# Half-size expert blocks, a second routing round and a reordered setup in an attention and expert kernel

**Profiler page.** One profiled execution on the slowest core, in us unless ns is written; L12 is line 12 of the kernel. 1 busy time (PEld: TensorE's weight loads), 2 busy tenths in 40 slices (PEclk: granted clock), 3 DMA queues, 4 the chain that ended last, 5 costly groups with the idle time before them and its releaser, 6 DMA issues.

```text
span 648.6 us, 10088 instructions
## 1 busy us (share of the span) xinstructions
PE 545.3 (84%) x3344; PEld 331.9 (51%) x3344; DVE 359.8 (55%) x986; ACT 268.3 (41%) x614; POOL 196.6 (30%) x239
## 2 busy tenths in 40 slices
PE   4998859999999999868998998998540899999980
PEld 2553425555555555436776776676430455555540
DVE  3574797767668644277778777777451221222210
ACT  2826631232223212168988677776300222222220
POOL 1002403322332221153355545542705022221221
PEclk9988979999999999979999899897855799999996
DMA  8997723223124000310533123313504244545425
GB/s 319 422 287 296 255 85 114 67 80 130 50 81 146 1 1 0 132 43 14 191 101 113 55 59 113 105 54 103 175 14 122 66 72 93 84 84 98 78 37 133
DMA packets 32553, 72.53 MB, mean 112 GB/s; under 512 B 4032, under 2 KB 19424, under 8 KB 30452
## 3 DMA queue, kind: packets, MB, share of 16 engines
q1 hardware_dynamic: 28088, 63.27, 29.5%
q0 software_dynamic: 4416, 8.63, 8.2%
HBM read 46.20 MB, written 27.33 MB: 113 GB/s over the span
## 4 chain that ended last, share of the span: by engine, by line
PE 54%; DVE 19%; DMA 8%; issue 6%; POOL 5%; SPq 3%; ACT 2%; POOLq 0%; DVEq 0%; ACTq 0%
PE ps L834 10%; PE ps L1143 8%; PE ps L1129 8%; PE ps L828 6%; DMA XR<-in_x 4%; PE ps L913 4%; PE ps L896 4%; PE ps L972 3%; DVE sN L1478 3%; PE ps L1075 2%; POOL slots_in L537 2%; PE ps L985 2%; PE ps L964 2%; ACT hTe L797 1%; POOL g L499 1%
## 5 line engine op out<-in xcount | busy, mean ns | idle before, releaser
L828 PE MATMUL ps<-CT,wkS 128*128 128x364 f32 x224 | 76.8, 493 | 11.8 <-DMA wkS<-in_wk 9.4
L744 ACT ACTIVATE pE<-sN,nmx 100x361 f32<-100x361 f32 x128 | 77.8, 608 | 7.7 <-DVE nmx L1478 7.7
L834 PE MATMUL ps<-wvS,CT 128*121 128x512 f32 x168 | 78.8, 618 | 0.0
L1478 DVE CUSTOM_DVE_ANT_0 sN<-ps,maskS 100x361 f32<-100x361 f32 x128 | 61.9, 531 | 11.6 <-PE ps L964 5.8
L608 POOL DMA_INDIRECT sums_out<-yb,backI x20 | 31.1, 1554 | 109.7 <-ACT yb L807 105.7
L828 PEld LDWEIGHTS ps<-CT,wkS 128*128 128x128 f32 x224 | 43.4, 198 | 37.7 <-issue 14.0
L972 PE MATMUL ps<-ident,pE 100*121 100x100 f32 x384 | 61.0, 287 | 1.4 <-ACT pT L735 1.1
L1143 PE MATMUL ps<-VS,hTe 118*128 x120 | 56.7, 609 | 5.5 <-ACT hTe L797 5.5
L972 PEld LDWEIGHTS ps<-ident,pE 100*121 100x121 f32 x384 | 49.6, 192 | 21.2 <-issue 19.9
L1603 DVE TENSOR_TENSOR hb<-ps,b1B 128x352 f32<-128x352 f32 x20 | 10.5, 525 | 88.3 <-PE ps L1129 88.3
L735 ACT COPY pT<-ps 121x300 f32<-121x300 f32 x128 | 51.7, 405 | 17.2 <-PE ps L972 17.0
(11 more groups left out here) (251 smaller groups left out, 951.3 us busy)
## 6 DMA issues: line engine op xcount, KB each, us to landing
slots_in<-zeros SPq DMA_DIRECT2D x8, 1848.0 KB, 8.2
VS<-in_w SPq DMA_DIRECT2D x6, 1024.0 KB, 14.4
CT<-in_ew SPq DMA_DIRECT2D x8, 704.0 KB
VS<-in_ew SPq DMA_DIRECT2D x8, 672.0 KB
xin<-slots_in SPq DMA_DIRECT2D x20, 264.0 KB, 2.8
CT<-in_ctxT SPq DMA_DIRECT2D x7, 728.0 KB, 19.9
ahead<-in_w SPq DMA_DIRECT2D x2, 1024.0 KB, 14.9
sums_out<-XR SPq DMA_DIRECT2D x8, 200.0 KB
```

The lines of the kernel that those rows point to most:

```text
L744: act.activation(pE[0:S, q, 0:T], sN[0:S, q, 0:T], ACT.Exp, scale=-1.0, bias=nmx[0:S, h_:h_ + 1], accum_out=sums[0:S, j, h_:h_ + 1]).then_ ...
L828: mm = pe.matmul(ps[:, at, 0:TP], wkS[:, k, m * P:(m + 1) * P], ctx(b)[:, k * TP:(k + 1) * TP], start=(k == 0), stop=(k == KC - 1))
L834: mm = pe.matmul(ps[0:TC, at, :], ctx(b)[:, k * TP + c * TC:k * TP + (c + 1) * TC], wvS[:, k, :], start=(k == 0), stop=(k == KC - 1))
L1478: dve.tensor_tensor_reduce(out=sN[0:S, q, 0:T], in0=ps[0:S, q, 0:T], in1=maskS[0:S, j, 0:T], scale=-1.0, scalar=3.4e38, op0=ALU.add, op1=A ...
```

**Timings so far.**

| what | before |
|---|---|
| time, median of 3 runs | 655.86 us (654.63 to 660.86) |
| profiled execution: time, span | 650.6 us, 648.6 us |
| busy: TensorE, VectorE, ScalarE, GpSimd | 84%, 55%, 41%, 30% |
| TensorE busy in 40-60, 60-80, 80-100 us | 17.84, 16.80, 12.52 us |
| TensorE busy and granted clock in 490-500, 500-510, 520-540 us | 0.00 at 0.50, 5.72 at 0.51, 19.13 at 1.00 |
| VectorE, one addition of the bias `hb` (L1603), 128x352 | 525 ns |
| VectorE, one copy `xT` out of PSUM (L1589), 128x512 | 692 ns |
| VectorE, one pass over 128x2048 f32 in SBUF (L1202) | 1218 ns |
| VectorE, token columns of a block (L1593, L1594, L1595) | 145, 204, 214 ns |
| last accumulating scatter done; end of the span | 635.73 us; 648.6 us |

**Computes.**

```python
# B, S, D = 8, 100, 512 tokens; context 8 x 361 x 512
x = x + _L0_xattn_ref(_layernorm(x), ctx, ...)   # summary row per batch, layernorm
x = x + _L0_ffn_ref(_layernorm(x), w1, w2, g)    # ternary weights, 8-bit rows, gelu
x = x + _L1_xattn_ref(_layernorm(x), ctx, ...)   # 16 heads, softmax over 361
x = x + _L1_ffn_ref(_layernorm(x), ...)          # 8 experts, top 2, H = 352:
    top_scores, top_idx = top_k(x @ gate_w.T + gate_b + bias, 2)
    gates = softmax(top_scores)
    out = sum over the 2 experts of gates * (silu(x @ w1[e].T + b1[e]) @ w2[e].T + b2[e])
```

**Change tried.** Expert blocks become 64 rows; a step takes two of them, each half with its own expert. The products of the halves go to partitions 0 to 63 and 64 to 127 of one PSUM bank, alternating. The second half's weights are first copied by VectorE to the fixed tiles `w1B` and `w2B`. As a step can now hold both rows of a token, the share of a token's second expert goes to a second region of `sums_out`; the two regions are read, added and stored at the end. Batches 4 and 5 are routed before 6 and 7; TensorE gets filling products. In the setup the tokens are loaded before `wout`, the first rows use `h` and not the buffer that holds the summary row, the statistics of later rows move into the loop, and ScalarE takes over one pass of the rounding.

```diff
+BR = P // 2
+NBLK = (B * S * TOPK + E * (BR - 1)) // BR
+STEPS = NBLK // 2
+FIRST, THEN = 4, 6
+FILL, FILL_LONG = 6, 10
@@ loads, setup
             sp.dma_start(winS, win).then_inc(sem("win_in"), 16)
+            for rows in S_PARTS:
+                sp.dma_start(XR[rows], x[rows]).then_inc(sem("x_rows_in"), 16)
             sp.dma_start(woutS, wout).then_inc(sem("wout_in"), 16)
-            for rows in S_PARTS:
-                sp.dma_start(XR[rows], x[rows]).then_inc(sem("x_rows_in"), 16)
...
+            sp.wait_ge(sem("summ_ready"), 1)
+            sp.dma_start(summ_dram, summ).then_inc(sem("scratch_out"), 16)
             for c in range(2):
                 sp.wait_ge(sem("pe_once"), c + 2)
                 sp.dma_start(stage(1, c + 2), w2[c + 2]).then_inc(sem(f"ahead_in{c}"), 16)
-            sp.wait_ge(sem("summ_ready"), 1)
-            sp.dma_start(summ_dram, summ).then_inc(sem("scratch_out"), 16)
@@ rows(b), VectorE
+                xq_ = xq[0:S] if b else h[0:S, 0:D]
-                if not b:
-                    dve.wait_ge(sem("scratch_out"), 16)
-            ffn_rows(0, lambda: row_stats(1, 4))
+            ffn_rows(0, lambda: row_stats(2, 3))
             w_scale(1)
             first_scale(0)
-            row_stats(4, B)
-            dve.wait_ge(sem("rs_all"), 2)
@@ body(b) of phase A, VectorE
                     first_scale(b + 1)
+                    if b < B - 3:
+                        row_stats(b + 3, b + 4)
@@ routing, VectorE
+            pick_best(0, FIRST, THEN)
+            pick_second(FIRST, THEN)
             finish5(B - 1)
...
             take_logits(B - 2, 1)
+            make_shares(FIRST, THEN, 2)
+            make_slots(FIRST, THEN, 3, 2)
             take_logits(B - 1, 2)
-            pick_best(0, FIRST, B)
-            pick_second(FIRST, B)
-            last_totals()
-            make_shares(FIRST, B, 2)
-            make_slots(FIRST, B, 3, 2)
+            pick_best(0, THEN, B)
+            pick_second(THEN, B)
+            dve.wait_ge(sem("hot"), 2)
+            more_totals(THEN, B)
+            make_shares(THEN, B, 3)
+            make_slots(THEN, B, 5, 3)
@@ GpSimd
-            send(FIRST, B, 2)
+            send(FIRST, THEN, 2)
+            send(THEN, B, 3)
@@ TensorE, after the attention
+            def fill(products):
+                for i in range(products):
+                    pe.matmul(ps[:, 6, KC * S:512], ident[:, :], ident[:, 0:512 - KC * S], start=True, stop=True)
...
             logits(B - 3, 0)
+            fill(FILL)
...
             logits(B - 2, 1)
+            fill(FILL)
+            more_places(FIRST, THEN, 3, 2)
             turn_z(B - 1, 2)
             logits(B - 1, 2)
-            last_places()
+            fill(FILL)
+            more_places(THEN, B, 5, 3)
+            last_counts()
             pe.wait_ge(sem("experts_in"), 48 * E)
+            hold_clock(FILL_LONG)
@@ step(s, j, u), TensorE
                     for k in range(KC):
-                        mm = pe.matmul(ps[:, 2 + j, 0:EH], xT[:, j, k, :], CT[:, e, k * EH:(k + 1) * EH],
-                                       start=(k == 0), stop=(k == KC - 1))
+                        for w, rows in zip((CT[:, e, k * EH:(k + 1) * EH], w1B[:, j, k * EH:(k + 1) * EH]), halves):
+                            mm = pe.matmul(ps[rows, 2 + j, 0:EH], xT[:, j, k, rows], w,
+                                           start=(k == 0), stop=(k == KC - 1))
...
                     for c in range(3):
-                        mm = pe.matmul(ps[:, 7 - j, :], hTe[0:EC, 1 - j, c, :], vs(e)[0:EC, c * D:(c + 1) * D],
-                                       start=(c == 0), stop=(c == 2))
+                        for w, rows in zip((vs(e)[0:EC, c * D:(c + 1) * D], w2B[0:EC, 1 - j, c * D:(c + 1) * D]), halves):
+                            mm = pe.matmul(ps[rows, 7 - j, :], hTe[0:EC, 1 - j, c, rows], w,
+                                           start=(c == 0), stop=(c == 2))
@@ copy_x and step, VectorE
-                dve.tensor_copy(xT[:, j].rearrange("p k s -> p (k s)"), ps[:, j, :]).then_inc(sem("xT"), 1)
+                dve.tensor_copy(xT[:, j].rearrange("p k s -> p (k s)"), ps[:, j, :])
+                e = block_expert(mybir.EngineType.DVE, s, 1)
+                if s > 1:
+                    dve.wait_ge(sem("h_mm"), s - 1)
+                dve.tensor_copy(w1B[:, j], CT[:, e, 0:KC * EH]).then_inc(sem("xT"), 1)
...
-                    e = block_expert(mybir.EngineType.DVE, s)
-                    take_x(s, j, e)
+                    es = [block_expert(mybir.EngineType.DVE, s, half) for half in range(2)]
+                    for half, rows in enumerate(halves):
+                        take_x(s, j, es[half], rows, half)
+                    if s > 1:
+                        dve.wait_ge(sem("y_mm"), s - 1)
+                    dve.tensor_copy(w2B[0:EC, j], vs(es[1])[0:EC, 0:3 * D])
                     alone(dve, ("h_mm", s + 1))
-                    dve.tensor_tensor(hb[:, j], ps[:, 2 + j, 0:EH], b1B[:, e, :], ALU.add).then_inc(sem("h_biased"), 1)
+                    for half, rows in enumerate(halves):
+                        ins = dve.tensor_tensor(hb[rows, j], ps[rows, 2 + j, 0:EH], b1B[rows, es[half], :], ALU.add)
+                    ins.then_inc(sem("h_biased"), 1)
@@ the end, SyncE (70% of the columns, then 30%) and VectorE
-            sp.dma_start(out.rearrange("b s d -> (b s) d"), sums_out[0:B * S]).then_inc(sem("x_kept"), 16)
+            for i, at in enumerate(lin_parts):
+                sp.dma_start(x_lin[:, at], linear(sums_out[0:B * S])[:, at]).then_inc(sem(f"x_in{i}"), 16)
+                sp.dma_start(s_lin[:, at], linear(sums_out[SECOND:SECOND + B * S])[:, at]).then_inc(sem(f"x_in{i}"), 16)
+            for i, at in enumerate(lin_parts):
+                sp.wait_ge(sem("x_taken"), STEPS + i + 1)
+                sp.dma_start(linear(out.rearrange("b s d -> (b s) d"))[:, at], x_lin[:, at]).then_inc(sem("x_kept"), 16)
...
+                dve.tensor_tensor(x_lin[:, at], x_lin[:, at], s_lin[:, at], ALU.add).then_inc(sem("x_taken"), 1)
```

More of the change, by code:

```diff
@@ L35 @@
 TOPK = 2
-NBLK = (B * S * TOPK + E * (P - 1)) // P
+BR = P // 2
+NBLK = (B * S * TOPK + E * (BR - 1)) // BR
+STEPS = NBLK // 2
 ZW = D + E + 8
 C_TOK = D + E
-RB = B * S // P + 1
-FIRST = 4
+RB = -(-B * S // BR)
+SECOND = B * S + P
+LIN = B * S * D // P
+LIN_CUT = LIN * 7 // 10
+FIRST, THEN = 4, 6
+FILL, FILL_LONG = 6, 10
 LN_EPS, RMS_EPS = 1e-5, 1e-6
@@ L70, in block_kernel @@
         summ_dram = nc.dram_tensor("summary_rows", [B, D], F32, kind="Internal").ap()
-        slots_in = nc.dram_tensor("slots_in", [(E * RB + 1) * P, ZW], F32, kind="Internal").ap()
-        sums_out = nc.dram_tensor("sums_out", [B * S + P, D], F32, kind="Internal").ap()
+        slots_in = nc.dram_tensor("slots_in", [(E * RB + 1) * BR, ZW], F32, kind="Internal").ap()
+        sums_out = nc.dram_tensor("sums_out", [SECOND + B * S, D], F32, kind="Internal").ap()
         swo_dram = nc.dram_tensor("wo_scales", [D], F32, kind="Internal").ap()
@@ L162, in block_kernel @@
         need, own = sb(rr, "need", [P, 6, E]), sb(rr, "own", [1, E])
-        blk_e, blk_p, blk_q, blk_no = (sb(rr, n_, [1, NBLK, E]) for n_ in ("blk_e", "blk_p", "blk_q", "blk_no"))
         blk_f = sb(rr, "blk_f", [1, 4, NBLK])
@@ L198, in block_kernel @@
         xin, xT = sb(cc, "xin", [P, 2, ZW]), sb(cc, "xT", [P, 2, KC, P])
-        vacant = sb(cc, "vacant", [P, NBLK])
-        share, backI = sb(cc, "share", [P, NBLK]), sb(cc, "backI", [P, NBLK], I32)
+        vacant = sb(cc, "vacant", [P, STEPS])
+        share, backI = sb(cc, "share", [P, STEPS]), sb(cc, "backI", [P, STEPS], I32)
         hb, hs, hTe = sb(cc, "hb", [P, 2, EH]), sb(cc, "hs", [P, 2, EHP]), sb(cc, "hTe", [P, 2, 3, P])
         yb = sb(cc, "yb", [P, 2, D])
+        w1B, w2B = sb(cc, "w1B", [P, 2, KC * EH]), sb(cc, "w2B", [P, 2, 3 * D])
+        blk_e, blk_p, blk_q, blk_no = (sb(cc, n_, [1, NBLK, E]) for n_ in ("blk_e", "blk_p", "blk_q", "blk_no"))
         cc.close()
@@ L250, in blocks @@
         def blocks(body):
-            for s in range(NBLK + 1):
+            for s in range(STEPS + 1):
                 body(s, s % 2, s // 2)
@@ L258, in within, with block_expert @@
         def within(s, ahead):
-            return s + ahead < NBLK
-        def block_expert(engine, s):
-            return nc.values_load(blk_x[0:1, bass.ds(s, 1)], engines=[engine], min_val=0, max_val=E - 1,
+            return s + ahead < STEPS
+        halves = (slice(0, BR), slice(BR, P))
+        x_lin = XR[:].rearrange("p b d -> p (b d)")
+        s_lin = z[:].rearrange("p b w -> p (b w)")
+        lin_parts = (slice(0, LIN_CUT), slice(LIN_CUT, LIN))
+        def block_expert(engine, s, half):
+            return nc.values_load(blk_x[0:1, bass.ds(2 * s + half, 1)], engines=[engine], min_val=0, max_val=E - 1,
                                   skip_runtime_bounds_check_because="it is a count held to E - 1 when made")
@@ L341, in no_slots @@
```

(134 more changed lines are left out.)

20 lines of the change are left out of this document (9 added, 11 removed).

**Estimate beforehand.** The prediction took TensorE to set the pace in the expert blocks, with VectorE taking over by some 0.3 us a step after the change. Terms: -24.8 + 5 - 7 - 6 + 3 = -30 us, so 626 us, range 608 to 645.

**After the run.** The edit saved 3.3% of the run time.

| what | before | after |
|---|---|---|
| time, median of 4 runs | 657.15 us (654.63 to 660.86) | 635.20 us (633.09 to 638.12) |
| ratio, 95% interval | | 0.9665 (0.9595 to 0.9734) |
| profiled execution: time, span | 650.6 us, 648.6 us | 633.09 us, 631.3 us |
| busy: TensorE, VectorE | 84%, 55% | 86%, 65% |

What follows compares the result with a forecast made beforehand.

Steps and rivals of the forecast that it cites:

- The halves side by side: Expert blocks: products of both halves overlap, 16 steps each keep TensorE about as long as a block did; 24.8 us less.
- serial halves: Expert steps: halves run one after another, each step 5.2 us more, kernel about 709 us; chance of slower 0.06.
- VectorE taking over the pace: Expert steps: weight copies, doubled bias and expert-number reads make VectorE need 6.2 to 6.8 us a step; 5 us back.
- The end: After the last accumulating store: two reads, an addition and a store replace a 12.8 us copy; 3 us more.
- Routing and the clock: Before the expert blocks: four instead of eight sends follow the last slots, first product at full clock; 6 us less.
- the half clock: First expert product: no longer runs at half clock (4.78 against 2.37 us); part of the 6 us less.
- The setup: Setup: the 8.37 us store row 0 waits for and part of the statistics leave the chain; 7 us less.

**Why the prediction was right, and where it was not.**

**The main cause.** The kernel became 22 us faster (635.20 against 657.15 us, ratio 0.9665) because 16 steps of two 64-row halves replace 20 blocks of 128 rows, and a step takes hardly longer than a block: 6.29 against 6.19 us. The two halves' products lie in different columns of the array and run side by side, 0.01 us apart. With four empty steps added the kernel took 660.29 us, 25.1 us more, and the whole gain was gone. With the two halves of each product kept apart by a small full-width product, a step took 10.48 us and the kernel 704.48 us.

**The halves side by side: right.** The prediction took this from the attention mix, where products in four column groups last 256 ns each and yet come 31 ns apart. It expected 16 steps at the pace of a block, 24.8 us less. The trace shows 23.4 us less over the steady steps. It named serial halves as the way to slower, at about 709 us; forcing them apart gave 704.48. That the two are so near is partly luck: a step grew by 4.2 us and not by 5.2, as halves of neighbouring products still overlapped, and the 709 rest on a time 9 us too low. The Trainium skill, "TensorE: Matmul & The Clock Gate", section "Measured speedup vs the span model", gives 2.38 times for three column tiles of 32. Here one half kept alone took 2.51 us and two halves of 64 columns side by side take 2.37, about twice the pace, so the traces agree with the kind of gain.

**VectorE taking over the pace: did not happen in the steady steps.** The prediction gave 5 us back, for two weight copies, a doubled bias and three reads of expert numbers. The copies were sized well: 1.75 us estimated, and 0.96 and 0.89 us measured, as the groups of VectorE in the kernel after show (525 to 600 us: count, busy us, mean ns, idle before):

```profile
L1683 DVE TENSOR_TENSOR hb<-ps,b1B 64x352 f32<-64x352 f32 x24 | 12.5, 522 | 18.2 <-PE ps L1181 18.1
L1680 DVE COPY w2B<-VS 118x1536 f32 x12 | 11.5, 960 | 0.9
L1661 DVE COPY w1B<-CT 128x1408 f32 x12 | 10.7, 894 | 0.2
```

What failed is the sum of 6.2 to 6.8 us a step, with gaps and register reads around the instructions. All VectorE instructions of this stretch are busy for 56.6 us, 4.7 us in each of its 12 steps, and VectorE still waits 18.1 of the 75 us for TensorE's first product, so the gaps and reads hide in that wait. The step grew by 0.10 us, 1.6 us in 16 steps, not 5.

**The end: mis-sized, 8.8 us for 3.** The scatter that was read as the last ended at 635.73 us, and the copy was put at 12.8 us. It was the last but one; the copy itself took 7.3 us. The reads of both regions, the additions and the stores take 16.15 us in its place. The new end was thus sized well (12.8 + 3 = 15.8 us), and the old one was put 5.5 us too long. With one copy put back, which leaves out the second expert's share, the kernel took 626.63 us, 8.6 us less.

**Routing and the clock: 6 us less was forecast, 1.7 more came.** From the first attention score to the first expert product 1.8 us were gained. The four sends fewer saved 5.35 us where 5.2 was forecast: the last send started 4.95 us after the last slot numbers, not 10.30. But these numbers came 2.5 us later, counted from the first score, and 1.0 us more passed from the last send to the first product, for which VectorE now also copies weights (0.91 us). From the first product to the third 3.5 us were lost. The step that failed here is the half clock: the fillings did raise it, to a granted 1.00, but they ended at 493.6 us, TensorE then stood nearly idle, and the clock had fallen to 0.50 when the first product started at 499.10 us. That product took 4.98 us, about as long as in the kernel before (4.78). The lines of the kernel before for the second product, and then the weight copy ahead of it in the kernel after:

```profile
511.64 2.63 PE ps L1129 x8
```

```profile
506.11 0.91 DVE w1B L1661
507.14 4.28 PE ps L1181 x16
```

The second product took 4.28 us instead of 2.63, and the pause ahead of it 3.06 us (504.08 to 507.14) instead of 1.49 (510.15 to 511.64), as VectorE's weight copy now comes on top of its other work there: unlike in the steady steps, VectorE does stand in the path. With fillings up to both products they took 2.61 and 2.59 us, the pause stayed, and the span was 4.4 us shorter.

**The setup: 4.8 us for 7.** The first batch's rows indeed no longer wait for the 8.37 us store of the summary row. But with the tokens loaded ahead of them, the weights `wout` of the summary row land later: their product waited 3.8 us and ran in part at a lower clock (0.54 granted from 52 to 54 us), and the summary row was ready at 56.82 us instead of 53.44. So the step that had waited for the store began at 61.75 us, hardly earlier than the 61.92 of before. With the tokens behind `wout` again, the first second-layer product of the ternary FFN started at 89.7 us instead of 93.7: the new order of the loads took back 4.0 of the 8.8 us that the other parts of the setup earned.

**Sum.** Terms against the traces: blocks -19.8 forecast and -23.4 measured, setup -7 and -4.8, routing with the first two steps -6 and +1.7, the end +3 and +8.8; 0.3 us more went between setup and attention. This is -30 against -17.3 us between the profiled executions and -22 between the medians. Setup, routing and end were all forecast too favourably; that the 5 us charged for VectorE did not come made up for part of it, which is luck, and the range of 608 to 645 us took in the rest. How the other 5 us between -17.3 and -22 spread over the stages in the timed runs was not tried. Nor was a kernel without any fillings, or routing in one round alone.

**What to carry to other kernels.**

When groups are padded to a block size, halving the block and giving each half of the array's columns its own weights can cut the padding at almost no cost per step (0.10 us of 6.29 here); check on an existing product in the kernel that column groups overlap, and count the copies that give the second half fixed weights. Price what the smaller block forces elsewhere: here the same token could stand twice in one scatter, and the second region that cures this took back 8.6 us at the end. Let fillings for the clock reach up to the product that they are for: those that ended 5.5 us ahead of it left it at a granted 0.50 and 4.98 us, those that reached it at 1.00 and 2.61 us.

**What the runs showed of the hardware that was not expected.**

TensorE started products ahead of earlier ones in the program when they used other columns. With all products of one half ahead of the other's, the second half's first record started with three of the first half still to start, and a step took 7.52 us; with a small full-width product between the halves it took 10.48. The Trainium skill, "TensorE: Matmul & The Clock Gate", section "The mechanism", says that products start and end strictly in program order. The starts in this trace differ from that, and the step's time bears them out. One full-width product of 8 columns between the two halves of a product ended the overlap of these two.
